# A two-graph attention kernel: edge scores computed as keys times weighted queries, with the left and right column blocks of the outer rows in one matmul

## The chip, the cores and the metric

The kernel runs on eight cores of one Trainium2 chip. Each core handles 2 of the 16 graphs with the same program and other data; there is no traffic between cores. The metric is the device time of the slowest core in microseconds, as a median of several executions.

## The reference, cut to what matters

Per graph `x` is 512 x 384 and `adj` 512 x 512. Two blocks follow each other: the first has two layers of gated edge attention, the second one soft attention layer. The change is in the scores of the first block:

```
for l in range(2):
    m_left  = einsum('bsh,oh->bso', h, W_left[l])
    m_right = einsum('bsh,oh->bso', h, W_right[l])
    u_left  = einsum('bih,bjh->bij', h, m_left)  / sqrt(384)
    u_right = einsum('bih,bjh->bij', h, m_right) / sqrt(384)
    u = u_left on and above the diagonal, u_right below it, times adj
    attention = exp(u) * adj, divided by its row sums
    h = relu(layer_norm(attention @ (h @ W_lin[l].T + b_lin[l])))
```

Then `x = x + h`, another layer norm, and a softmax attention of the second kind (`_L1_gnn_ref`) with its own left, right and self values. `u_left[i, j]` can be read as h_i · (W_left h_j) or as (W_left^T h_i) · h_j; both give the same number.

## The kernel before, in words

All matmuls of this part are in fp32r, and each product is made of three (`mm3`, L715): high part by high part, high by low, low by high. A tensor X has therefore two tiles, X_hi and X_lo. In `pe.matmul(dst, a, b)` a is the stationary operand (128 x 128, loaded into the array) and b the moving one; in a profile row `score<-ht_hi,mix` names the moving operand first.

The program works in passes s = 0..5: 0 and 1 are layer 0 of graph 0 and 1, 2 and 3 are layer 1 of the two, 4 and 5 the second block. Passes 0 to 3 are the ones that matter here. In each of them TensorE (PE) runs, in the order in which the code is written:

1. `mix_keys` "ml" and "mr" (L762): the weighted features, 27 matmuls of 512 columns each, into `ring` banks. ScalarE (ACT) rounds each bank into the high part of the tile `mix` (L512), VectorE (DVE) makes the low part (L1293, semaphore `mixed_lo`). In passes 1 and 2 `context(s-1)` (48 matmuls of 386 columns) follows, in pass 3 `context(2)` stands between "ml" and "mr".
2. `edge_scores_first` (L920): scores of row blocks J = 0 and 1. A row block J is 128 keys j, its columns are the 512 queries i; `edge_left` makes the columns up to the diagonal, `edge_right` those from the diagonal on.
3. `values` (L792, 36 matmuls of 384 columns, not in pass 0), `transposes` of the next pass' features (L897, 12 matmuls of 128 columns).
4. `edge_scores` (L937) for J = 2 and J = 3; each waits for `masked` of row block J-2, whose score banks it overwrites. In pass 3 the transposes stand between J = 2 and J = 3.
5. The next pass' `mix_keys` "ml", which waits for `ht_hi_done` and `ht_lo_done` of the new features (L505 on ACT, L1277 on DVE); after pass 3 it is `values(4, "hl")` (L790 and L801) that waits for all three `ht_lo_done`, and then `context(3)`, which waits for the last low part of the values (L397 on POOL, GpSimd).

DVE's `mask_of(s, J)` (L1322) waits for `score_full`, merges the two triangles of the diagonal block with a predicated copy (L1335) and multiplies by the adjacency (L1337 or L1340, and L1343). ACT's `exp_of` (L536), POOL's `weights_of` (L409) and the splits of the weights (L565, L403) follow. On DVE the order is fixed by the code too: in pass 3 it is `edge_rows(2)`, the scale chain with `mixed_lo_of(3, "mr", ...)` between its steps, `residual(2)`, `mask_of(3, 0)`, `pre_norm(4)`, `mask_of(3, 1)`, `features(4)`.

The column counts before: `edge_left` is 256, 256, 384, 512 columns for J = 0..3, `edge_right` 512, 384, 256, 256, because no matmul is made narrower than MIN_N = 256. Every count is run 9 times (three contraction blocks k, three products).

Of the kernel before, what the change touches and what calls it, by code (L numbers as in the profile page):

```python
# [23 lines left out]
I32 = mybir.dt.int32  # L24
ALU = mybir.AluOpType
# [4 lines left out]
P = 128  # L30
B, S, H = 16, 512, 384
BC = B // CORES
NB = S // P
NC = H // P
# [3 lines left out]
ROOT_H = float(H) ** -0.5  # L38
MIN_N = 256
# [55 lines left out]
def mixed_number(s, name, k):  # L95

    return 6 * s + (NC if name == "mr" else 0) + k
# [11 lines left out]
def gnn_kernel(nc, x_in, adj_in, adjt_in, w_in, vec_in, lnab_in, out):  # L109
    with ExitStack() as ctx:  # L110
        def sb(name, shape, dt=F32):
            return ctx.enter_context(nc.sbuf_tensor(name, shape, dt))

        def sem(name):
            return ctx.enter_context(nc.semaphore(name))
# [3 lines left out]
        score = [ctx.enter_context(nc.psum_tensor(f"score{k}", [P, 512], F32)) for k in range(4)]  # L119
# [10 lines left out]
        mix = sb("mix", [P, 4 * NC * S], F32R)  # L130
        ml_hi, ml_lo, mr_hi, mr_lo = (
            mix[:, q * NC * S:(q + 1) * NC * S].rearrange("p (c s) -> p c s", c=NC) for q in range(4))
        hl_hi = [sb(f"hl_hi{x}", [P, NB, VW], F32R) for x in range(2)]
        hl_lo = [sb(f"hl_lo{x}", [P, NB, VW], F32R) for x in range(2)]
        hr_hi, hr_lo = ([r.rearrange("p (b v) -> p b v", b=NB) for r in pair]
# [5 lines left out]
        adjn = [sb(f"adjn{x}", [P, NB * H]) for x in range(2)]  # L141
        hs = [adjn[x][:, :].rearrange("p (b v) -> p b v", b=NB) for x in range(2)]
        AT = [sum(S - P * k for k in range(J)) for J in range(NB + 1)]
# [25 lines left out]
        low = sb("low", [P, P])  # L169
# [33 lines left out]
        mixed_lo = sem("mixed_lo")  # L203
# [23 lines left out]
        score_full = sem("score_full")  # L227
        upper_full = sem("upper_full")
        upper_copied = sem("upper_copied")
        masked = sem("masked")  # L230
# [17 lines left out]
        def count(s, k, per=NB):  # L248
            return s * per + k + 1
# [41 lines left out]
        def weight_split(s, J):  # L291

            if (s, J) in DVE_SPLITS:
                return weight_lo_dve, DVE_SPLITS.index((s, J)) + 1
            return weight_lo, count(s, J) - sum((s, J) > d for d in DVE_SPLITS)
# [418 lines left out]
        def _(pe):  # L714
            def mm3(dst, a, b, start, stop):  # L715
                pe.matmul(dst, a[0], b[0], start=start, stop=False)  # L716
                pe.matmul(dst, a[0], b[1], start=False, stop=False)  # L717
                return pe.matmul(dst, a[1], b[0], start=False, stop=stop)  # L718

            def feat(s, k, lo, hi):  # L720
                return ht_hi[s % 2][:, k, lo:hi], ht_lo[s % 2][:, k, lo:hi]
# [160 lines left out]
            def transposes(s):  # L882
# [4 lines left out]
                for b in order:  # L887
# [4 lines left out]
                    for k in range(NC):  # L892
# [7 lines left out]
                        if b == order[-1]:  # L900
                            m.then_inc(ring_full, 1)

            def edge_left(s, J, ks):

                lw = max(MIN_N, (J + 1) * P)
                for k in ks:
                    mm3(score[2 * (J % 2)][:, 0:lw], (ml_hi[:, k, J * P:(J + 1) * P], ml_lo[:, k, J * P:(J + 1) * P]),
                        feat(s, k, 0, lw), k == 0, k == NC - 1)

            def edge_right(s, J, ks):  # L910

                rl = min(S - MIN_N, J * P)
                for k in ks:
                    m = mm3(score[2 * (J % 2) + 1][:, rl:S],
                            (mr_hi[:, k, J * P:(J + 1) * P], mr_lo[:, k, J * P:(J + 1) * P]),
                            feat(s, k, rl, S), k == 0, k == NC - 1)
                    if k == NC - 1:
                        m.then_inc(score_full, 1)

            def edge_scores_first(s):  # L920

                for J in range(2):
                    if s > 0:

                        pe.wait_ge(masked, count(s, J) - 2)
                    edge_left(s, J, range(NC))
                if s == 0:
                    pe.wait_ge(mixed_lo, mixed_number(s, "mr", NC - 1) + 1)
                    for J in range(2):
                        edge_right(s, J, range(NC))  # L930
                    return
                for k in range(NC):
                    pe.wait_ge(mixed_lo, mixed_number(s, "mr", k) + 1)
                    for J in range(2):
                        edge_right(s, J, [k])

            def edge_scores(s, J):  # L937

                pe.wait_ge(masked, count(s, J) - 2)
                edge_left(s, J, range(NC))  # L940
                edge_right(s, J, range(NC))

            def soft_scores(s):

# [39 lines left out]
            for s in range(4):  # L984
                mix_keys(s, "ml", 0)
                if s == 3:
                    context(2)
                mix_keys(s, "mr", 1)
                if 0 < s < 3:
                    context(s - 1)  # L990

                pe.wait_ge(mixed_lo, mixed_number(s, "ml", NC - 1) + 1)
                edge_scores_first(s)
                if s > 0:
                    values(s, "hl", 2)
                if s < 3:
                    transposes(s + 1)
                edge_scores(s, 2)
                if s == 3:
                    transposes(4)  # L1000
                edge_scores(s, 3)
# [32 lines left out]
        def _(dve):  # L1034
            chain = {"n": 0}

            def mark(ins):

                ins.then_inc(dve_chain, 1)
                chain["n"] += 1  # L1040
                return chain["n"]
# [280 lines left out]
            def mask_of(s, J):  # L1322

                x = s % 2
                left, right = score[2 * (J % 2)], score[2 * (J % 2) + 1]
                lo, hi = J * P, (J + 1) * P
                t = td[:, J, :]
                dve.wait_ge(score_full, count(s, J))
                if s > 0:

                    dve.wait_ge(*weight_split(s - 1, J))
                elif J == 0:

                    dve.wait_ge(first_w_lo, NC)
                mark(dve.copy_predicated(right[:, lo:hi], low[:, :].bitcast(I32), left[:, lo:hi]))  # L1335
                if J > 0:
                    dve.scalar_tensor_tensor(t[:, 0:lo], left[:, 0:lo], ROOT_H, adjt[x][:, J, 0:lo], ALU.mult, ALU.mult)  # L1337
                    rest = slice(lo, S)
                else:
                    dve.scalar_tensor_tensor(t[:, P:S], right[:, P:S], ROOT_H, adjn[x][:, P:S], ALU.mult, ALU.mult)  # L1340
                    rest = slice(0, P)
                dve.wait_ge(dve_chain, chain["n"])
                dve.scalar_tensor_tensor(t[:, rest], right[:, rest], ROOT_H,  # L1343
                                         adjn[x][:, AT[J]:AT[J] + rest.stop - rest.start],
                                         ALU.mult, ALU.mult).then_inc(masked, 1)

            def weight_of(s, J):

# [65 lines left out]
            for s in range(4):  # L1414
                if s > 0:
                    mask_of(s - 1, 2)
                    mask_of(s - 1, 3)
                    if s == 3:
                        weight_by_dve(2, 3)
                mixed_lo_of(s, "ml")  # L1420
                if s == 3:
                    edge_rows(2)
                    scaling = edge_scale()
                    for b in range(NB // 2):
                        next(scaling)
                        centre(2, b)
                    next(scaling)
                    mixed_lo_of(s, "mr", [0])
                    next(scaling)
                    next(scaling)  # L1430
                    mixed_lo_of(s, "mr", [1])
                    finish(scaling)
                    for b, last in enumerate(residual(2)):
                        if b == 1:
                            mixed_lo_of(s, "mr", [2])
                        if b == 3:
                            mask_of(s, 0)
                    scaling = pre_scale(last)
                    for b in range(3):
                        next(scaling)  # L1440
                        values_bias(s, "hl", V_LIN + s // 2, [b])
                    finish(scaling)
                    pre_norm(4, xhat)
                    mask_of(s, 1)
                    values_bias(s, "hl", V_LIN + s // 2, [NB - 1])
                    features(s + 1)
                    continue
# [95 lines left out]
```

## Time and profile before

| | us |
|---|---|
| median of 3 runs | 272.09 |
| the profiled execution's own time | 272.01 |
| its span, slowest core | 270.5 |
| span, fastest core | 269.3 |
| PE busy | 252.3 |
| DVE busy | 169.4 |
| POOL busy | 122.3 |
| ACT busy | 110.2 |

The span runs from the first to the last instruction that the profiler sees on that core; the execution's own time has 1.5 us more around it. A matmul's duration in a row runs up to its modelled end and overlaps with the next one; what a matmul costs when PE is never idle is the distance from its start to the next start.

### The profile page before, as it was taken

What the parts mean: (1) busy time and instruction counts of PE and PEld (TensorE: products, weight loads), DVE (VectorE), ACT (ScalarE), POOL (GpSimd) and SP (SyncE); (2) the same over time, 40 slices, a digit from 0 to 9 for tenths busy, and PEclk for the clock granted to TensorE, in tenths of its full rate; (3) what the DMA queues carried; (4) which work ended last, traced back from release to release, by engine and by line L of the source; (5) the groups of instructions that cost most, each with busy time, mean ns of one, the idle gap of its engine ahead of it and who ended that gap; (6) DMA issues with size and microseconds to landing.
All of it is one profiled execution on the core that took longest, in us unless ns stands there. A gap on an engine that the chain in (4) does not pass through costs nothing.

```text
span 270.5 us, 4912 instructions; the slowest of 8 cores (269.3 to 270.5 us)
## 1 busy us (share of the span) xinstructions
PE 252.3 (93%) x1438; PEld 236.1 (87%) x1438; DVE 169.4 (63%) x508; ACT 110.2 (41%) x201; POOL 122.3 (45%) x136
## 2 busy tenths in 40 slices
PE   5899999999999999999999999999999999999910
PEld 5788699889999889999898999999998999999910
DVE  1648834145648143749437888937967667855895
ACT  2462325553176522275633218732445654224110
POOL 2197007744069800066540625995319643502470
PEclk9999999999999999999999999999999999999995
DMA  6997005924100300000011000000000000000302
GB/s 147 283 298 225 0 4 99 310 87 122 46 2 0 87 0 2 1 2 1 0 44 47 0 0 2 1 0 2 0 0 6 0 0 2 1 2 0 116 30 87
DMA packets 8697, 13.94 MB, mean 52 GB/s; under 512 B 736, under 2 KB 7136, under 8 KB 8672
## 3 DMA queue, kind: packets, MB, share of 16 engines
q1 hardware_dynamic: 8240, 13.05, 16.7%
q10 hardware_dynamic: 432, 0.59, 0.7%
q8 instruction: 12, 0.20, 0.3%
q14 instruction: 13, 0.11, 0.1%
HBM read 12.06 MB, written 1.57 MB: 50 GB/s over the span
## 4 chain that ended last, share of the span: by engine, by line
PE 82%; DVE 8%; issue 5%; DMA 2%; POOL 1%; DVEq 0%; ACT 0%; ACTq 0%; POOLq 0%
PE ring L716 15%; PE ring L718 15%; PE ring L717 15%; PE score L717 7%; PE score L716 7%; PE score L718 7%; PE ring L897 2%; PE ring L772 2%; PE ring L773 2%; PE ring L776 2%; DMA xres<-in_x 2%; PE ring L790 2%; PE score L975 1%; PE ring L822 1%; POOL w_lo L439 1%
## 5 line engine op out<-in xcount | busy, mean ns | idle before, releaser
L409 POOL TENSOR_TENSOR td<-td,adjt 128x512 f32<-128x512 f32 x13 | 16.6, 1292 | 64.5 <-ACT td L536 64.5
L403 POOL TENSOR_TENSOR d_lo<-td,d_hi 128x512 fp32r<-128x512 f32 (+1 forms) x22 | 30.2, 1393 | 14.9 <-ACT d_hi L565 14.9
L716 PE MATMUL ring<-w_hi,ht_hi 128*128 128x384 f32 x96 | 32.3, 337 | 0.0
L718 PE MATMUL ring<-w_hi,ht_lo 128*128 128x384 f32 x96 | 32.3, 337 | 0.0
L717 PE MATMUL ring<-w_lo,ht_hi 128*128 128x384 f32 x96 | 32.3, 336 | 0.0
L716 PE MATMUL score<-ht_hi,mix 128*128 128x256 f32 (+2 forms) x96 | 31.4, 327 | 0.0
L717 PE MATMUL score<-ht_lo,mix 128*128 128x256 f32 (+2 forms) x96 | 31.1, 324 | 0.0
L718 PE MATMUL score<-ht_hi,mix 128*128 128x256 f32 (+2 forms) x96 | 30.9, 322 | 0.0
L1293 DVE TENSOR_TENSOR mix<-ring,mix 128x512 fp32r<-128x512 f32 x24 | 15.8, 687 | 23.4 <-ACT mix L512 23.2
L716 PE MATMUL ring<-hl_hi,d_hi 128*128 128x386 f32 x84 | 28.6, 341 | 0.0
L718 PE MATMUL ring<-hl_hi,d_lo 128*128 128x386 f32 x84 | 28.5, 340 | 0.0
L717 PE MATMUL ring<-hl_lo,d_hi 128*128 128x386 f32 x84 | 28.5, 339 | 0.0
L390 POOL TENSOR_TENSOR w_lo<-w_stage,w_hi 128x384 fp32r<-128x384 f32 x21 | 21.3, 1045 | 7.7 <-ACT w_hi L498 7.7
L512 ACT ACTIVATE mix<-ring 128x512 fp32r<-128x512 f32 x24 | 13.5, 599 | 24.6 <-PE ring L718 15.7
L565 ACT ACTIVATE d_hi<-td 128x512 fp32r<-128x512 f32 (+1 forms) x24 | 15.7, 667 | 15.6 <-POOL td L409 7.5
L716 PEld LDWEIGHTS score<-ht_hi,mix 128*128 128x128 f32 x96 | 18.0, 188 | 1.2
L717 PEld LDWEIGHTS score<-ht_lo,mix 128*128 128x128 f32 x96 | 18.1, 188 | 1.1
L718 PEld LDWEIGHTS score<-ht_hi,mix 128*128 128x128 f32 x96 | 18.1, 188 | 1.1
L571 ACT ACTIVATE xhat<-ring,small 128x384 f32<-128x384 f32 x16 | 9.3, 581 | 23.3 <-DVE small L1128 23.3
L718 PEld LDWEIGHTS ring<-w_hi,ht_lo 128*128 128x128 f32 x96 | 18.0, 188 | 0.0
L716 PEld LDWEIGHTS ring<-w_hi,ht_hi 128*128 128x128 f32 x96 | 18.0, 188 | 0.0
L717 PEld LDWEIGHTS ring<-w_lo,ht_hi 128*128 128x128 f32 x96 | 18.0, 188 | 0.0
(184 smaller groups left out, 629.5 us busy)
## 6 DMA issues: line engine op xcount, KB each, us to landing
w_stage<-in_w SPq DMA_DIRECT2D x7, 576.0 KB, 4.9
adjt<-in_adjt SPq DMA_DIRECT2D x2, 1024.0 KB, 9.8
xres<-in_x SPq DMA_DIRECT2D x6, 192.0 KB, 9.0
vec<-in_vec SPq DMA_DIRECT2D x1, 960.0 KB, 11.1
out<-xres SPq DMA_DIRECT2D x1, 768.0 KB, 3.8
out<-xres SPq DMA_DIRECT2D x4, 192.0 KB, 1.9
adjt<-in_w SPq DMA_DIRECT2D x1, 576.0 KB, 9.0
vec<-in_vec SPq DMA_DIRECT2D x1, 576.0 KB, 11.9
```

What stands on the lines that cost most here:

```text
L390: pool.tensor_tensor(w_lo[:, n % 3, k, :], stage_of(n)[:, k, :], w_hi[:, n % 3, k, :].bitcast(F32), ALU.subtract).then_inc(w_lo_done, 1)
L403: pool.tensor_tensor(d_lo[:, J, 0:w], td[:, J, 0:w], d_hi[:, J, 0:w].bitcast(F32), ALU.subtract).then_inc(weight_lo, 1)
L409: pool.tensor_tensor(td[:, J, 0:S], td[:, J, 0:S], adjt[s % 2][:, J, :], ALU.mult).then_inc(weight_done, 1)
L512: act.activation(hi[:, k, :], bank(name, s, k)[:, :], ACT.Copy).then_inc(mixed_hi, 1)
L565: act.activation(d_hi[:, J, 0:w], td[:, J, 0:w], ACT.Copy).then_inc(weight_hi, 1)
L571: act.activation(rows_of[q][:, b, :], bank("c", q, b)[:, 0:H], ACT.Copy, scale=rden[:, b:b + 1]).then_inc(context_read, 1)
L716: pe.matmul(dst, a[0], b[0], start=start, stop=False)
L717: pe.matmul(dst, a[0], b[1], start=False, stop=False)
L718: return pe.matmul(dst, a[1], b[0], start=False, stop=stop)
L772: pe.matmul(bank(name, s, c)[:, :], w[0], high, start=k == 0, stop=False)
L773: pe.matmul(bank(name, s, c)[:, :], w[1], high, start=False, stop=False)
L1293: dve.tensor_tensor(lo[:, k, :], bank(name, s, k)[:, :], hi[:, k, :].bitcast(F32), ALU.subtract).then_inc(mixed_lo, 1)
```

## The change

- The stationary operand of every edge score matmul is now the feature block J (`edge_block`, a slice of `ht`), the moving one the weighted features `ml` or `mr` (in `mix`). `W_left` and `W_right` of both layers are handed over untransposed by the host, so that `mix` holds W^T h.
- Since both `ml` and `mr` are now moving operands against the same stationary block, the new `edge_pair` makes, for J = 0, left block 0 and right block 0 in one matmul of 2 x 128 columns, and the same for J = 3 with blocks 3. Its moving operand is two runs of 128 columns, `2 * NC * S` elements apart (`both_mixed`).
- Column counts after: `edge_left` 256, 384, 384 for J = 1, 2, 3; `edge_right` 384, 384, 256 for J = 0, 1, 2; `edge_pair` 256 for J = 0 and for J = 3. Each again 9 times.
- `edge_scores_first` starts with the left part of J = 1 only and waits for `masked` of block 3 of the pass before at once; then, for each k, it waits for `mixed_lo` of mr k and issues pair 0, right 0, right 1. Pass 0 now does this too; before it waited for all of mr.
- `mask_of` takes the two halves of the diagonal block from where they now lie: for J = 0 both in score0, for J = 3 both in score3. Its last instruction covers 128 columns for J = 0 and 3 and the same columns as before for J = 1 and 2, so DVE runs the same number of instructions of the same sizes.

PE in pass 1, the scores of J = 0 and 1: one contraction block k of the right parts. Before:

```order
L716 MATMUL score1<-ht_hi1,mix 128x512 [waits mixed_lo]
L717 MATMUL score1<-ht_lo1,mix 128x512
L718 MATMUL score1<-ht_hi1,mix 128x512
L716 MATMUL score3<-ht_hi1,mix 128x384
L717 MATMUL score3<-ht_lo1,mix 128x384
L718 MATMUL score3<-ht_hi1,mix 128x384
```

After, the same place:

```order
L717 MATMUL score0<-mix,ht_hi1 128x256 [waits mixed_lo]
L718 MATMUL score0<-mix,ht_hi1 128x256
L719 MATMUL score0<-mix,ht_lo1 128x256
L717 MATMUL score1<-mix,ht_hi1 128x384
L718 MATMUL score1<-mix,ht_hi1 128x384
L719 MATMUL score1<-mix,ht_lo1 128x384
L717 MATMUL score3<-mix,ht_hi1 128x384
L718 MATMUL score3<-mix,ht_hi1 128x384
L719 MATMUL score3<-mix,ht_lo1 128x384
```

The 512-column group on score1 is a 384-column one now, and in front of it there is a 256-column group, the pair, which takes the place of the left part of J = 0.

PE in pass 0, the scores of J = 3 (left part into score2, right part into score3), where the left-out rows are the other two blocks k. Before:

```order
L716 MATMUL score2<-ht_hi0,mix 128x512 [waits masked]
L717 MATMUL score2<-ht_lo0,mix 128x512
L718 MATMUL score2<-ht_hi0,mix 128x512
...
L716 MATMUL score3<-ht_hi0,mix 128x256
L717 MATMUL score3<-ht_lo0,mix 128x256
L718 MATMUL score3<-ht_hi0,mix 128x256
```

After:

```order
L717 MATMUL score2<-mix,ht_hi0 128x384 [waits masked]
L718 MATMUL score2<-mix,ht_hi0 128x384
L719 MATMUL score2<-mix,ht_lo0 128x384
...
L717 MATMUL score3<-mix,ht_hi0 128x256
L718 MATMUL score3<-mix,ht_hi0 128x256
L719 MATMUL score3<-mix,ht_lo0 128x256
```

The left part has 384 columns in place of 512; the 256-column group is the pair now.

```diff
+        both_mixed = mix[:, :].rearrange("p (side half c s) -> p side half c s", side=2, half=2, c=NC)
...
+            def edge_block(s, J, k):
+                return feat(s, k, J * P, (J + 1) * P)
+
             def edge_left(s, J, ks):
-                lw = max(MIN_N, (J + 1) * P)
+                w = {0: 0, 1: 2 * P, 2: 3 * P, 3: 3 * P}[J]
                 for k in ks:
-                    mm3(score[2 * (J % 2)][:, 0:lw], (ml_hi[:, k, J * P:(J + 1) * P], ml_lo[:, k, J * P:(J + 1) * P]),
-                        feat(s, k, 0, lw), k == 0, k == NC - 1)
+                    mm3(score[2 * (J % 2)][:, 0:w], edge_block(s, J, k), (ml_hi[:, k, 0:w], ml_lo[:, k, 0:w]),
+                        k == 0, k == NC - 1)
+
+            def edge_pair(s, J, ks):
+                dst = score[0][:, 0:2 * P] if J == 0 else score[3][:, 2 * P:S]
+                pair = [both_mixed[:, :, half, :, J * P:(J + 1) * P] for half in range(2)]
+                for k in ks:
+                    m = mm3(dst.rearrange("p (side i) -> p side i", side=2), edge_block(s, J, k),
+                            (pair[0][:, :, k, :], pair[1][:, :, k, :]), k == 0, k == NC - 1)
+                    if J == 3 and k == NC - 1:
+                        m.then_inc(score_full, 1)
 
             def edge_right(s, J, ks):
-                rl = min(S - MIN_N, J * P)
+                lo = {0: P, 1: P, 2: 2 * P}[J]
                 for k in ks:
-                    m = mm3(score[2 * (J % 2) + 1][:, rl:S],
-                            (mr_hi[:, k, J * P:(J + 1) * P], mr_lo[:, k, J * P:(J + 1) * P]),
-                            feat(s, k, rl, S), k == 0, k == NC - 1)
+                    m = mm3(score[2 * (J % 2) + 1][:, lo:S], edge_block(s, J, k), (mr_hi[:, k, lo:S], mr_lo[:, k, lo:S]),
+                            k == 0, k == NC - 1)
...
             def edge_scores_first(s):
-                for J in range(2):
-                    if s > 0:
-                        pe.wait_ge(masked, count(s, J) - 2)
-                    edge_left(s, J, range(NC))
-                if s == 0:
-                    pe.wait_ge(mixed_lo, mixed_number(s, "mr", NC - 1) + 1)
-                    for J in range(2):
-                        edge_right(s, J, range(NC))
-                    return
+                if s > 0:
+                    pe.wait_ge(masked, count(s, 1) - 2)
+                edge_left(s, 1, range(NC))
                 for k in range(NC):
                     pe.wait_ge(mixed_lo, mixed_number(s, "mr", k) + 1)
-                    for J in range(2):
-                        edge_right(s, J, [k])
+                    edge_pair(s, 0, [k])
+                    edge_right(s, 0, [k])
+                    edge_right(s, 1, [k])
 
             def edge_scores(s, J):
                 pe.wait_ge(masked, count(s, J) - 2)
                 edge_left(s, J, range(NC))
-                edge_right(s, J, range(NC))
+                if J == 2:
+                    edge_right(s, J, range(NC))
+                else:
+                    edge_pair(s, J, range(NC))
...
+                own = {0: left[:, P:2 * P], 1: right[:, lo:hi], 2: right[:, lo:hi], 3: right[:, lo:hi]}[J]
+                own_left = right[:, 2 * P:3 * P] if J == 3 else left[:, lo:hi]
...
-                mark(dve.copy_predicated(right[:, lo:hi], low[:, :].bitcast(I32), left[:, lo:hi]))
+                mark(dve.copy_predicated(own, low[:, :].bitcast(I32), own_left))
```

## Rows read from the trace of the kernel before

**Rows 1.** The page's first lines: span, and busy time (share) and instructions of each engine

```profile
span 270.5 us, 4912 instructions; the slowest of 8 cores (269.3 to 270.5 us)
PE 252.3 (93%) x1438; PEld 236.1 (87%) x1438; DVE 169.4 (63%) x508; ACT 110.2 (41%) x201; POOL 122.3 (45%) x136
```

**Rows 2.** The page's chain that ended last, by engine

```profile
PE 82%; DVE 8%; issue 5%; DMA 2%; POOL 1%; DVEq 0%; ACT 0%; ACTq 0%; POOLq 0%
```

**Rows 3.** Windows: length, busy us (instructions) of PE, PEld, DVE, ACT, POOL, then clock, DMA

```profile
46.70:67.80 21.10, 21.10 (x105) 18.64 (x104) 8.99 (x24) 9.70 (x15) 11.08 (x10) 1.00 0.58 178
```

**Rows 4.** Waits of PE: engine, line, what released it; us, times, longest

```profile
PE ring L790 <- DVE ht_lo L1277: 0.4, 2, 0.2
```

**Rows 5.** Groups by form on PE: 512-column score matmuls of one of three lines

```profile
L716 PE MATMUL score<-ht_hi,mix 128*128 128x512 f32 x24 | 9.6, 398 | 0.0
```

**Rows 6.** Timeline of PE, first scores of pass 1: start, us, engine, line, shapes

```profile
67.80 0.28 PE L716 MATMUL score<-ht_hi,mix 128*128 128x256 f32 x1
...
69.93 0.40 PE L716 MATMUL score<-ht_hi,mix 128*128 128x512 f32 x1
...
70.63 0.34 PE L716 MATMUL score<-ht_hi,mix 128*128 128x384 f32 x1
...
71.16 0.40 PE L716 MATMUL score<-ht_hi,mix 128*128 128x512 f32 x1
```

**Rows 7.** Timeline of PE, pass 0

```profile
33.89 0.28 PE L716 MATMUL score<-ht_hi,mix 128*128 128x256 f32 x1
...
38.07 0.34 PE L716 MATMUL score<-ht_hi,mix 128*128 128x384 f32 x1
...
39.65 0.38 PE L897 MATMUL ring<-ident,adjn 128*128 128x128 f32 x2
...
46.71 0.40 PE L772 MATMUL ring<-ht_hi,w_hi 128*128 128x512 f32 x1
```

**Rows 8.** Timeline of DVE and ACT, pass 0

```profile
38.41 0.30 DVE L1335 COPY_PREDICATED score<-low,score 128x128 f32<-128x128 int32 x1 [2.87 <-PE score L718]
...
39.08 0.28 DVE L1343 SCALAR_TENSOR_TENSOR td<-score,adjn 128x128 f32<-128x128 f32 x1
...
43.66 1.55 ACT L505 ACTIVATE ht_hi<-ring 128x512 fp32r<-128x512 f32 x3
```

**Rows 9.** Timeline of ACT and PE, from pass 1 into pass 2

```profile
82.14 2.04 ACT L505 ACTIVATE ht_hi<-ring 128x512 fp32r<-128x512 f32 x3 [0.30 <-DVE ring L1273]
...
87.00 0.39 PE L772 MATMUL ring<-ht_hi,w_hi 128*128 128x512 f32 x1
```

**Rows 10.** Timeline of PE, pass 3 and the values after it

```profile
152.84 0.39 PE L716 MATMUL score<-ht_hi,mix 128*128 128x512 f32 x1
...
162.97 0.38 PE L897 MATMUL ring<-ident,xhat 128*128 128x128 f32 x2
...
164.20 0.48 PE L716 MATMUL score<-ht_hi,mix 128*128 128x512 f32 x1
...
167.53 0.42 PE L790 MATMUL ring<-bias_rows,minus_r 128*128 128x384 f32 x1
...
174.64 0.34 PE L716 MATMUL ring<-hl_hi,d_hi 128*128 128x386 f32 x1
```

**Rows 11.** Timeline of DVE, ACT and POOL, pass 3 and after it

```profile
151.21 0.69 DVE L1293 TENSOR_TENSOR mix<-ring,mix 128x512 fp32r<-128x512 f32 x1
...
163.13 0.56 DVE L1343 SCALAR_TENSOR_TENSOR td<-score,adjn 128x384 f32<-128x384 f32 x1
...
165.02 1.89 DVE L1277 SCALAR_TENSOR_TENSOR ht_lo<-ring,ht_hi 128x512 fp32r<-128x512 f32 x3 [0.87 <-ACT ht_hi L505]
...
163.78 0.63 ACT L536 ACTIVATE td<-td 128x512 f32<-128x512 f32 x1 [1.33 <-DVE td L1343]
...
169.05 5.02 POOL L397 TENSOR_TENSOR hl_lo<-pt,hl_hi 128x384 fp32r<-128x384 f32 x4
```

**Rows 12.** Windows of L981 alone, fp32 matmuls of 128 columns: busy PE and PEld, clock

```profile
7.00:10.00 3.00, 3.00 (x29) 3.00 (x28) 1.00 1.01 278
```

More of the change, by code:

```diff
@@ L1334, in mask_of @@
                     dve.wait_ge(first_w_lo, NC)
-                mark(dve.copy_predicated(right[:, lo:hi], low[:, :].bitcast(I32), left[:, lo:hi]))
+                mark(dve.copy_predicated(own, low[:, :].bitcast(I32), own_left))
                 if J > 0:
                     dve.scalar_tensor_tensor(t[:, 0:lo], left[:, 0:lo], ROOT_H, adjt[x][:, J, 0:lo], ALU.mult, ALU.mult)
-                    rest = slice(lo, S)
                 else:
                     dve.scalar_tensor_tensor(t[:, P:S], right[:, P:S], ROOT_H, adjn[x][:, P:S], ALU.mult, ALU.mult)
-                    rest = slice(0, P)
                 dve.wait_ge(dve_chain, chain["n"])
-                dve.scalar_tensor_tensor(t[:, rest], right[:, rest], ROOT_H,
-                                         adjn[x][:, AT[J]:AT[J] + rest.stop - rest.start],
-                                         ALU.mult, ALU.mult).then_inc(masked, 1)
+                if J in (0, 3):
+                    dve.scalar_tensor_tensor(t[:, lo:hi], own, ROOT_H, adjn[x][:, AT[J]:AT[J] + P],
+                                             ALU.mult, ALU.mult).then_inc(masked, 1)
+                else:
+                    dve.scalar_tensor_tensor(t[:, lo:S], right[:, lo:S], ROOT_H, adjn[x][:, AT[J]:AT[J + 1]],
+                                             ALU.mult, ALU.mult).then_inc(masked, 1)
             def weight_of(s, J):
@@ L1520 @@
     f = np.ascontiguousarray
-    w = f(np.stack([np.swapaxes(np.asarray(m), 0, 1) for m in (
-        L0_gnn_W_left[0], L0_gnn_W_right[0], L0_gnn_W_lin[0],
-        L0_gnn_W_left[1], L0_gnn_W_right[1], L0_gnn_W_lin[1],
-        L1_gnn_W_left, L1_gnn_W_right, L1_gnn_W_self)]).reshape(3, 3, H, H))
+    w = f(np.stack([np.asarray(m) for m in (
+        L0_gnn_W_left[0], L0_gnn_W_right[0], np.swapaxes(np.asarray(L0_gnn_W_lin[0]), 0, 1),
+        L0_gnn_W_left[1], L0_gnn_W_right[1], np.swapaxes(np.asarray(L0_gnn_W_lin[1]), 0, 1),
+        *(np.swapaxes(np.asarray(m), 0, 1) for m in (L1_gnn_W_left, L1_gnn_W_right, L1_gnn_W_self)))]).reshape(3, 3, H, H))
     vec = np.stack([np.asarray(v) for v in (
```

## The prediction

> **What bounds the kernel now.** I read the page first: PE is busy 252.3 of 270.5 us, the next engine DVE 169.4 [rows 1], and the chain that ended last is PE for 82% [rows 2]. Then the windows by stage: from the start of pass 1's "ml" to its first score matmul PE is busy for 21.10 of 21.10 us at clock 1.00 [rows 3], and the other stages of passes 0 to 3 look the same. The waits of PE say it from the other side: behind the start-up, the last one is 0.4 us in two pieces, at L790, for the low parts of the features [rows 4]. So from 33.9 us on PE streams, and a column that it doesn't stream is time, as long as what it waits for still comes early enough. I therefore need two things: the price of a column, and the slack in front of each wait.
>
> **The price of a column.** A matmul's duration overlaps with the next (a 512-column one is shown with 398 ns [rows 5]), so I take distances between starts [rows 6]. Eighteen 256-column matmuls take 69.93 - 67.80 = 2.13 us, 0.118 each. Three of 512 take 70.63 - 69.93 = 0.70, 0.233 each. Three of 384 take 71.16 - 70.63 = 0.53, 0.177 each. So 128 columns cost 0.057 to 0.059 us between any two of these sizes; a step of 256 columns isn't yet held up by its weight load.
>
> **What is removed.** Per pass, by size of the matmul: before, 18 of 512, 18 of 384, 36 of 256; after, none of 512, 36 of 384, 36 of 256. Both have 72 matmuls and 72 weight loads. Eighteen matmuls become 128 columns shorter, nine of them in the right part of J = 0 and nine in the left part of J = 3; over four passes that is 72, the same 72 that the profile counts as 24 for each of three lines [rows 5]. 72 x 0.057 = **4.1 us**: 0.51 us in the first half of each pass' scores and 0.51 in J = 3.
>
> The Trainium skill has a measured spacing that speaks against this sum (TensorE: Matmul & The Clock Gate, "Back-to-back issue gap"): in a sustained stream of weight load and matmul, about 81 ns for 128 columns and 131 ns for 512. By it 128 columns are worth 17 ns, and the change 1.2 us, giving 270.8. This trace disagrees, with 0.233 us for 512 and 0.118 for 256, and the measurement decides.
>
> **What is exchanged at no cost.** Stationary and moving operand change places: each tile is still 128 x 128 on one side, and both were loaded or streamed before, from the same kind of tile. I put this at nothing. The host's arrays keep their shape, so the weight DMAs are the same. DVE has the same instructions with the same sizes; only the diagonal copy finds both halves in one bank for J = 0 and 3. The rows don't show such a copy in one bank; the one over two banks takes 0.30 us [rows 8], and should the other take double, 0.30 more, it would fit into the slack of pass 0 worked out next, barely. I take zero.
>
> **What is new: the pair.** 72 matmuls have a moving operand of two separate runs of 128 columns. No matmul of the trace has one. From below its price is 0.118 us, that of 256 columns in one run. From above: each run as dear as a whole 128-column instruction of the transposes, twelve of which lie between 162.97 and 164.20 [rows 10], 0.103 each, so 0.206 a pair. The farthest row is the fp32 matmuls at the start, about 0.11 us a record [rows 12] and two records for 128 columns, so 0.44 for 256. I take 0.118: the operand has the same 256 fp32r columns, and the jump between the runs comes once.
>
> **The waits, pass by pass**, with about 0.1 us from an end to its waiter (DVE ends L1343 at 163.13 + 0.56 = 163.69, ACT starts at 163.78 [rows 11]).
>
> Pass 0. The first scores start at 33.89 [rows 7]. After: 9 x 0.118 for the left part, then three groups of 0.35 + 0.53 + 0.53, so they end near 39.18 where it was 39.65. But J = 0 is now finished one 384-column group (0.53) before that end, at 38.65, not at 38.07, so its mask comes 0.58 later. It took from 38.41 to 39.08 + 0.28 = 39.36 [rows 8], now to 39.94. J = 2 starts at 39.18 + 1.22 for the transposes = 40.40, so 0.46 us of slack stay, less 0.1. ACT's `ht_hi` ends at 43.66 + 1.55 = 45.21 [rows 8], at worst 0.58 later for its last piece; PE comes at 46.71 - 1.02 = 45.69 [rows 7], and needs the first of three pieces then. No wait. Gain 1.02.
>
> Passes 1 and 2. The mask of J = 0 is covered by `values` (36 x 0.177 = 6.4 us). The features of the next pass are anchored to the transposes, which PE now ends 0.51 earlier; behind them PE has 0.51 less. From pass 1 into pass 2 `ht_hi` ends at 82.14 + 2.04 = 84.18 where PE wants it from 87.00 [rows 9], so 2.8 us of slack shrink to 2.3. Gain 1.02 each.
>
> Pass 3. Here DVE's work hangs on `context(2)`, from the "mr" part to `mask_of(3, 1)` almost without a gap, and so stays where it is while PE comes earlier. Its times in the old clock:
> - The last `mixed_lo` of mr ends at 151.21 + 0.69 = 151.90 [rows 11]. PE asked for it at 152.84 [rows 10]; now the left part is 9 x 0.118 shorter and two pairs (2 x 0.35) stand ahead, and the two right parts of J = 0 are 6 x 0.057 shorter: 152.84 - 1.06 + 0.70 - 0.34 = 152.14. That is 0.14 us after the operand is there. No wait, but nearly.
> - J = 3 started at 164.20. Ahead of it PE is 0.51 earlier, 163.69, but `masked` of J = 1 ends at 163.69 [rows 11] and releases at 163.79: 0.1 us given back.
> - J = 3 takes 0.51 less than its 3.33 us [rows 10], so it ends at 166.61. Then `values(4, "hl")` wants all three low parts. They follow ACT's exp at 163.78 [rows 11], which hangs on the same mask, and end at 165.02 + 1.89 = 166.91. With 0.1 for the way and the 0.08 that L790 adds, PE starts at 167.09, where it was 167.53. Of 1.02 us only 0.44 are left.
> - `context(3)` follows 7.11 us later, at 174.20 (before 174.64 [rows 10]); POOL's last value part ends at 169.05 + 5.02 = 174.07 [rows 11]. Just in time.
>
> Behind pass 3 nothing changes and everything hangs on PE's `context(3)`, so the gain goes through to the end. **Sum: 3 x 1.02 + 0.44 = 3.5 us.** The profiled execution took 272.01, 0.08 off the median, so I predict 268.5.
>
> **The rivals.**
> - *All of it is delivered (267.9)*: if DVE's chain in pass 3 moves up too. Against it: no row there shows DVE waiting for PE.
> - *More waits than I see (269 to 271)*. The thin places are named: J = 0's mask in pass 0, mr in pass 3, POOL's 174.07. A copy in one bank of 0.6 us, or each core's own scatter, turns them into waits of some tenths; all four passes losing the J = 3 half gives 272.0 - 2.0 = 270.0.
> - *The pair is dear (slower than before)*. One mechanism: PE reads a moving operand of two runs more slowly. At 0.206 us it adds 72 x 0.088 = 6.3, giving 274.8; at the fp32 price of 0.44, 72 x 0.32 = 23, giving 292. It decides from 0.118 + 3.5 / 72 = 0.167 us per pair on. For it: nothing in this trace. Against it: 128 columns in a row are long beside one jump. The Trainium skill has a sentence for it (Advanced Engine Details and Errata, "PSUM Cachelines"): any non-contiguous access pattern significantly slows matmuls, and every two consecutive elements should be contiguous. By the first half the pair is slow; by the second it isn't. No row here shows which.
> - *It doesn't do what it says (272)*: if a step were held by its weight load, fewer columns would change nothing. Rows 6 speak against it, as 256 columns step at half of 512.
>
> **How the numbers follow.** A change of 2% is 5.4 us, about what a measurement of this kernel is counted as telling from none; even the full 4.1 stays under it. Chances: the sum with pass 3's loss (268.0 to 269.0) 0.58; all delivered 0.13; more waits 0.17; the pair dear but under 0.24 us 0.05; the pair dearer than that 0.02; no effect 0.02; more than 5.4 us gained, for which I have no mechanism, 0.03. The range of 8 in 10 takes the first two and nearly all of the third, with 0.7 us below the full delivery for the rounding of the prices: 267.2 to 270.8. Faster by over 2% 0.03, within 2% 0.94, slower by over 2% 0.03.
>
> **What would show it.** In the profile after: 512-column score matmuls gone, 384-column ones 48 a line; the distance of starts within a pair 0.118 us; pass 0 from first score to the next "ml" 11.8 us (12.82 before); a PE wait for DVE's mask ahead of J = 3 in pass 3 of about 0.1 us, and one of about 0.4 at L790 for `ht_lo`; the stretches after `context(3)` as long as before. Wrong would make it a pair step above 0.13, a mask copy that takes longer than 0.30 us, or DVE's pass 3 chain starting earlier against `context(2)`.

## The result, and the profile after

| | before | after |
|---|---|---|
| median, us | 272.11 | 268.70 (268.45 to 268.75) |
| profiled execution, span of the slowest core | 270.5 | 267.2 |
| span, fastest core | 269.3 | 266.1 |
| PE busy | 252.3 | 248.7 |

The ratio to before is 0.9871, interval 0.9858 to 0.9883: 3.4 us faster, where 3.5 was predicted (268.5). By the bound of 2% this counts as no change, though the interval is clear of 1. One execution of the kernel before here (298.5 us), and one beside e2 and e5 to e7 (300.8 us), ran in a slower state: the medians count them (without them 272.09 and 271.71), the ratios do not.

The page of the kernel after, its span and busy line, which answer to [rows 1]; the chain, to [rows 2]:

```profile
span 267.2 us, 4911 instructions; the slowest of 8 cores (266.1 to 267.2 us)
...
PE 248.7 (93%) x1438; PEld 235.3 (88%) x1438; DVE 169.8 (64%) x508; ACT 110.0 (41%) x201; POOL 122.2 (46%) x136
...
PE 84%; DVE 5%; issue 4%; DMA 4%; ACT 1%; DVEq 0%; SPq 0%; ACTq 0%
```

PE is 3.6 us less busy and still the chain; the other engines are as busy as before. The groups by form on PE, which answer to [rows 5] (mean ns of one stands behind the busy time):

```profile
L717 PE MATMUL score<-mix,ht_hi 128*128 128x384 f32 x48 | 16.5, 343 | 0.0
...
L717 PE MATMUL score<-mix,ht_hi 128*128 128x256 f32 x48 | 13.4, 279 | 0.0
```

No score matmul of these passes has 512 columns any more; a line has 48 with 384 columns where it had 24. The timeline of PE at the start of pass 1, answering to [rows 6]:

```profile
66.74 0.28 PE L717 MATMUL score<-mix,ht_hi 128*128 128x256 f32 x1
...
67.82 0.28 PE L717 MATMUL score<-mix,ht_hi 128*128 128x256 f32 x1
67.93 0.28 PE L718 MATMUL score<-mix,ht_hi 128*128 128x256 f32 x1
68.05 0.28 PE L719 MATMUL score<-mix,ht_lo 128*128 128x256 f32 x1
68.17 0.33 PE L717 MATMUL score<-mix,ht_hi 128*128 128x384 f32 x1
```

The nine matmuls of the left part go first, then the first pair's three, at 67.82, 67.93 and 68.05: 68.17 - 67.82 = 0.35 us for three, 0.117 each. Two runs of 128 columns stream like one of 256.

Pass 0, from its first score to the next pass' "ml", answering to [rows 7]:

```profile
33.86 0.28 PE L717 MATMUL score<-mix,ht_hi 128*128 128x256 f32 x1
...
45.66 0.40 PE L773 MATMUL ring<-ht_hi,w_hi 128*128 128x512 f32 x1
```

The stretches between marks, from the timelines of PE on the profiled core of each kernel (first score matmul of a pass to the next pass' "ml"; in pass 3 to the first bias matmul of the values and to the first matmul of `context(3)`):

| stretch, us | before | after | gain | predicted |
|---|---|---|---|---|
| pass 0 | 12.82 | 11.81 | 1.01 | 1.02 |
| pass 1 | 19.20 | 18.14 | 1.06 | 1.02 |
| pass 2 | 19.09 | 18.05 | 1.04 | 1.02 |
| pass 3, to the values | 19.28 | 19.10 | 0.18 | 0.44 |
| pass 3, to `context(3)` | 26.39 | 26.21 | 0.18 | 0.44 |
| from `context(3)` to the end | 95.83 | 95.91 | -0.08 | 0 |

The mask of J = 0 in pass 0, which the pair makes later, in the timeline of DVE, answering to [rows 8]:

```profile
38.92 0.30 DVE L1350 COPY_PREDICATED score<-low,score 128x128 f32<-128x128 int32 x1 [3.41 <-PE score L719]
...
39.59 0.28 DVE L1357 SCALAR_TENSOR_TENSOR td<-score,adjn 128x128 f32<-128x128 f32 x1
```

It ends at 39.87, 6.01 us after the pass' first score at 33.86 (5.47 before).

So three passes give their full 1.02 and pass 3 gives less than half of what was left to it. Over all eight cores the medians of the stretch to `context(3)` are 26.31 before and 26.19 after (26.30 to 26.39, and 26.12 to 26.22), so the gain of pass 3 is nearer to 0.12; the experiment on the exchange will make it smaller still. The longest waits of PE after:

```profile
PE score L993 <- POOL hl_lo L386: 3.1, 1, 3.1
PE ring L791 <- DVE ht_lo L1289: 1.0, 3, 0.6
PE ring L717 <- DVE mix L1305: 0.9, 1, 0.9
```

The first is the start-up's. The second is the one of [rows 4]: it was 0.4 us in two pieces, and has a new piece of 0.6. The third lies in pass 0 ahead of the edge scores and varies from core to core (0.6 before). The timeline of PE, DVE and POOL there, answering to [rows 10, 11]:

```profile
145.09 0.28 PE L717 MATMUL score<-mix,ht_hi 128*128 128x256 f32 x1
...
160.67 0.41 PE L717 MATMUL score<-mix,ht_hi 128*128 128x384 f32 x1
...
163.28 0.28 PE L719 MATMUL score<-mix,ht_lo 128*128 128x256 f32 x1
164.19 0.41 PE L791 MATMUL ring<-bias_rows,minus_r 128*128 128x384 f32 x1 [0.63 <-DVE ht_lo L1289]
...
171.30 0.38 PE L717 MATMUL ring<-hl_hi,d_hi 128*128 128x386 f32 x1
...
159.97 0.56 DVE L1360 SCALAR_TENSOR_TENSOR td<-score,adjn 128x384 f32<-128x384 f32 x1
...
161.84 1.89 DVE L1289 SCALAR_TENSOR_TENSOR ht_lo<-ring,ht_hi 128x512 fp32r<-128x512 f32 x3 [0.85 <-ACT ht_hi L506]
...
165.85 5.01 POOL L398 TENSOR_TENSOR hl_lo<-pt,hl_hi 128x384 fp32r<-128x384 f32 x4
```

Seen from pass 3's first score, DVE's chain stands where it stood: the mask of J = 1 ends at 15.44 in both kernels (163.69 - 148.25 before, 160.53 - 145.09 after), the last low part of the features at 18.66 before and 18.64 after. PE's last score matmul would have been followed by the next at about 163.40. It starts at 164.19, though what it waits for is there at 161.84 + 1.89 = 163.73. And `context(3)` starts 0.44 us after POOL's last value part (165.85 + 5.01 = 170.86). These two gaps, both behind the end of the awaited work, are what the experiments went after. Of the two places, PE stands idle only in front of the values. In front of `context(3)` it has no idle time: the values take 171.30 - 164.19 = 7.11 us, as before, and their last matmul starts 0.18 us ahead, which is a normal step. There PE's own stream and POOL's part come together.

### The profile page after: what moved, and what is told of

Read it like the earlier page. It is cut to its first block, busy times and chain, and to the rows that moved or that the text cites. A ratio compares the mean times of both kernels' runs of the same rounds, so it can differ in the third digit from the quotient of the medians.

```text
span 267.2 us, 4911 instructions; the slowest of 8 cores (266.1 to 267.2 us)
## 1 busy us (share of the span) xinstructions
PE 248.7 (93%) x1438; PEld 235.3 (88%) x1438; DVE 169.8 (64%) x508; ACT 110.0 (41%) x201; POOL 122.2 (46%) x136
## 4 chain that ended last, share of the span: by engine, by line
PE 84%; DVE 5%; issue 4%; DMA 4%; ACT 1%; DVEq 0%; SPq 0%; ACTq 0%
PE ring L717 15%; PE ring L719 15%; PE ring L718 15%; PE score L718 6%; PE score L719 6%; PE score L717 6%; PE ring L774 3%; PE ring L773 3%; PE ring L777 3%; PE ring L898 2%; DMA td<-in_w 2%; PE ring L791 2%; PE score L987 1%; DMA xres<-in_x 1%; DVE ht_lo L1289 1%
## 5 line engine op out<-in xcount | busy, mean ns | idle before, releaser
L717 PE MATMUL score<-mix,ht_hi 128*128 128x384 f32 (+1 forms) x96 | 29.9, 311 | 0.0
L719 PE MATMUL score<-mix,ht_lo 128*128 128x384 f32 (+1 forms) x96 | 29.6, 308 | 0.0
L718 PE MATMUL score<-mix,ht_hi 128*128 128x384 f32 (+1 forms) x96 | 29.6, 308 | 0.0
L717 PEld LDWEIGHTS score<-mix,ht_hi 128*128 128x128 f32 x96 | 18.1, 188 | 0.3
L718 PEld LDWEIGHTS score<-mix,ht_hi 128*128 128x128 f32 x96 | 18.0, 188 | 0.1
L719 PEld LDWEIGHTS score<-mix,ht_lo 128*128 128x128 f32 x96 | 18.0, 188 | 0.0
```

## The experiments

The theory: PE pays per column (0.057 us for 128), wherever it doesn't wait; in pass 3 it waits, and each wait instruction that it meets idle costs it time of its own. The rivals: part of the gain comes from the exchange of the operands; pairs cost something; every column counts everywhere; the wait at the values is the bound. Of the results, the totals are medians; "values" and "context" are the times from pass 3's first score to the first bias matmul and to `context(3)` on the profiled core.

| kernel | total | before, same chip | pass 0 | values | context |
|---|---|---|---|---|---|
| a_after_again | 268.56 | 271.74 | 11.80 | 19.10 | 26.13 to 26.21 |
| e1_swap_only | 271.99 | 271.74 | 12.88 | 19.16 | 26.19 |
| e3_wide_last_pass3 | 268.60 | 271.74 | 11.80 | 19.10 | 26.21 |
| e4_waits_first | 268.53 | 271.74 | 11.81 | 18.81 | 26.17 |
| e2_split_pairs | 275.08 | 271.73 | 13.66 | 19.93 | 27.00 |
| e5_high_first | 268.69 | 271.73 | 11.81 | 18.29 | 26.27 |
| e6_high_first_waits_by_block | 267.90 | 271.73 | 11.80 | 18.30 | 25.27 |
| e7_wide_last_all | 270.19 | 271.73 | 12.35 | 19.09 | 26.19 |
| e8_wait_all_mr | 269.56 | 271.79 | 12.64 | 19.11 | 26.18 |
| e9_high_first_wide_pass3 | 268.24 | 271.79 | 11.80 | 18.81 | 25.77 |

**The changed kernel again.** No edit.

> The changed kernel once more, so that the next three are compared with it on one chip. Both theories: 268.5 to 268.8 us, ratio to before 0.987.

268.56 us, ratio 0.9882 (0.9868 to 0.9895). The eight cores of this profile give the spread of the marks: values 19.09 to 19.12, context 26.13 to 26.22.

**The exchange of operands alone.** All widths, waits and orders of the kernel before:

```diff
-                    mm3(score[2 * (J % 2)][:, 0:lw], (ml_hi[:, k, J * P:(J + 1) * P], ml_lo[:, k, J * P:(J + 1) * P]),
-                        feat(s, k, 0, lw), k == 0, k == NC - 1)
+                    mm3(score[2 * (J % 2)][:, 0:lw], feat(s, k, J * P, (J + 1) * P),
+                        (ml_hi[:, k, 0:lw], ml_lo[:, k, 0:lw]), k == 0, k == NC - 1)
```

and the same for the right part, with the weights untransposed.

> The kernel before with only the association turned round (feature block stationary, weighted features moving, weights handed over untransposed); all column counts and waits as before, no pair. Theory (only the columns count): no change, 272.0 to 272.2 us, steps of 0.118, 0.177 and 0.233 us for 256, 384 and 512 columns. Rival (part of the gain comes from which operand is stationary): 0.5 us or more faster than before.

271.99 us, ratio 1.0006 (0.9997 to 1.0015): nothing in the total. The exchange is only what makes the pair possible, and the gain is in the columns. By stretches it isn't quite nothing, and on all eight cores alike: passes 0 and 2 are 0.06 and 0.12 us longer than before (12.88, 19.21), and in pass 3 the values start 0.12 earlier (19.16). Why is open. For pass 3 this matters:

```profile
148.44 0.28 PE L716 MATMUL score<-mix,ht_hi 128*128 128x256 f32 x1
...
174.63 0.41 PE L716 MATMUL ring<-hl_hi,d_hi 128*128 128x386 f32 x1
```

With every column of the kernel before, `context(3)` starts at 26.19 here (26.17 to 26.23 over the eight cores), where the changed kernel has 26.12 to 26.22. So the fewer columns bring nothing measurable in pass 3; the 0.18 us of the table above come with the exchange alone (0.20). The fewer columns by themselves are worth 1.07, 1.08 and 1.16 us in passes 0 to 2.

**Each pair as two matmuls.**

```diff
-            def edge_pair(s, J, ks):
...
+            def edge_half(s, J, ks, side):
+                at = side * P if J == 0 else (2 + side) * P
+                dst = score[0 if J == 0 else 3][:, at:at + P]
+                hi, lo = ((ml_hi, ml_lo), (mr_hi, mr_lo))[side]
+                for k in ks:
+                    m = mm3(dst, edge_block(s, J, k), (hi[:, k, J * P:(J + 1) * P], lo[:, k, J * P:(J + 1) * P]),
+                            k == 0, k == NC - 1)
...
```

The nine left halves of J = 0 go ahead of the wait for mr, the right halves stand where the pairs stood.

> The changed kernel with each pair of 2 x 128 columns made as two matmuls of 128 columns with a weight load each (144 matmuls in place of 72). Theory (a step can't be shorter than its weight load of about 0.10 to 0.11 us, as the transposes' 0.103 shows): 0.21 to 0.22 per pair in place of 0.118, so 72 x 0.1 = 7 us, of which about 0.7 fall into waits in pass 3: 274.5 to 275.5, slower than before. Rival (a step follows its columns, 0.058 for 128): the same as the changed kernel, 268.6. Second rival (fp32r of 128 columns falls to the price of fp32, 0.22 for 128): 72 x 0.32 = 23 us, 291.

275.08 us, ratio 1.0121 (1.0103 to 1.0140), slower than before. Its timeline of PE in pass 0, the last nine halves of J = 0 before a right part follows:

```profile
34.95 0.27 PE L717 MATMUL score<-mix,ht_hi 128*128 128x128 f32 x1
35.05 0.28 PE L718 MATMUL score<-mix,ht_hi 128*128 128x128 f32 x1
35.17 0.28 PE L719 MATMUL score<-mix,ht_lo 128*128 128x128 f32 x1
...
35.84 0.28 PE L719 MATMUL score<-mix,ht_lo 128*128 128x128 f32 x1
35.95 0.39 PE L717 MATMUL score<-mix,ht_hi 128*128 128x384 f32 x1
```

A step of 128 columns is (35.95 - 34.95) / 9 = 0.111 us, nearly that of 256. Pass 0 is (13.66 - 11.80) / 18 = 0.103 us longer per pair. So the 128 diagonal columns of the second side come for 0.007 us inside a pair, and for 0.11 on their own. The kernel before would likewise have gained only 0.007 us from a matmul of 128 columns in place of its MIN_N = 256. Passes 0 to 2 give 1.86, 1.80 and 1.95 us, pass 3 only 0.79 to `context(3)` (27.00 against 26.21), since there it fills waits.

**J = 3 as wide as before, in pass 3 alone.**

```diff
-                w = {0: 0, 1: 2 * P, 2: 3 * P, 3: 3 * P}[J]
+                w = {0: 0, 1: 2 * P, 2: 3 * P, 3: S if s == 3 else 3 * P}[J]
...
-                if J == 2:
+                if J == 2 or s == 3:
                     edge_right(s, J, range(NC))
...
```

> The changed kernel, but in pass 3 alone the scores of J = 3 are as wide as before (left 512, right 256 in one run, no pair): nine matmuls have 128 columns more. Theory (in pass 3 PE waits at L791 anyway, and the four waits that stand there one after another cost 0.4 us only when they are met with PE idle): the change's narrowing there is worth nothing; from the first score of pass 3 to L791 18.9 to 19.1 us (19.10 in the changed kernel), total 268.5 to 268.7, so the same or 0.1 to 0.2 faster. Rival (columns are worth 0.057 us each time): 0.51 us slower than the changed kernel, 269.2.

268.60 against 268.56 on the same chip, and the values start at 19.10 with either width. Its end of J = 3:

```profile
163.59 0.28 PE L719 MATMUL score<-mix,ht_lo 128*128 128x256 f32 x1
164.02 0.41 PE L791 MATMUL ring<-bias_rows,minus_r 128*128 128x384 f32 x1
```

The last score matmul starts 0.43 us ahead of the values, where the changed kernel has 164.19 - 163.28 = 0.91. The wider matmuls only fill the wait, and nothing is gained or lost: the half of the change at J = 3 is worth 0.00 in this pass. The rival that each column counts everywhere, 0.51 us here, falls.

**Satisfied waits moved ahead.** In front of the values of pass 4:

```diff
+            wait_weight(4, 0)
+            pe.wait_ge(bias_ready, 1)
+            wait_bank("hl", 4, 0)
             for k in range(NC):
                 wait_feat(4, k)
-            values(4, "hl", 0)
+            values(4, "hl", 0, waited=True)
```

where `waited` leaves these three out behind.

> The changed kernel with three waits that have long been satisfied (weights, biases, bank) moved ahead of the wait for the last low part of the features, in front of the values of pass 4. Theory (each wait instruction behind the last-satisfied one costs about 0.105 us on PE's sequencer): the start of L791 comes 0.3 us earlier, 18.8 us after pass 3's first score; of this 0.1 to 0.2 arrive at the first matmul of context(3), because POOL's last value part is then what it waits for. Total 268.4 to 268.6. Rival (the 0.42 us is semaphore latency from DVE): nothing moves, 19.1 us.

```profile
163.68 0.41 PE L791 MATMUL ring<-bias_rows,minus_r 128*128 128x384 f32 x1 [0.35 <-DVE ht_lo L1292]
...
161.65 1.89 DVE L1292 SCALAR_TENSOR_TENSOR ht_lo<-ring,ht_hi 128x512 fp32r<-128x512 f32 x3 [0.85 <-ACT ht_hi L506]
```

From the last low part (161.65 + 1.89 = 163.54) to L791 it is now 0.14 us, where the changed kernel had 164.19 - 163.73 = 0.46. Three wait instructions less behind the late one give 0.32 us, 0.107 each. The profile of the changed kernel also has a record of each of the four, under PEldq, the sequencer's part for PE's weight loads (duration in ns, then the start in us): the late one, L758, then weights, biases and bank:

```profile
L758 PEldq EVENT_SEMAPHORE  x1: 51/51/51, 163.8 to 163.8; - x1
L761 PEldq EVENT_SEMAPHORE  x1: 51/51/51, 163.9 to 163.9; - x1
L796 PEldq EVENT_SEMAPHORE  x1: 51/51/51, 164.0 to 164.0; - x1
L744 PEldq EVENT_SEMAPHORE  x1: 51/51/51, 164.1 to 164.1; - x1
```

They follow each other at 0.1 us, though the last three have nothing to wait for. That settles the first gap. But `context(3)` stays at 26.17 and the total at 268.53: of the 0.1 to 0.2 us that I had expected there, nothing arrives.

**High parts first.** Block 0 of these values needs the low parts only for its last three matmuls (`values` itself then leaves the wait for `bias_ready` out):

```diff
-            for k in range(NC):
-                wait_feat(4, k)
-            values(4, "hl", 0)
+            wait_weight(4, 0)
+            pe.wait_ge(bias_ready, 1)
+            wait_bank("hl", 4, 0)
+            add_bias(4, "hl", 0, 0)
+            for k in range(NC):
+                wait_feat_hi(4, k)
+                for part in range(2):
+                    pe.matmul(bank("hl", 4, 0)[:, 0:H], feat(4, k, 0, P)[0], weight(0, k)[part], start=False, stop=False)
+            for k in range(NC):
+                wait_feat(4, k)
+                m = pe.matmul(bank("hl", 4, 0)[:, 0:H], feat(4, k, 0, P)[1], weight(0, k)[0],
+                              start=False, stop=k == NC - 1)
+            m.then_inc(ring_full, 1)
+            values(4, "hl", 0, range(1, NB))
```

> The changed kernel with block 0 of the values after pass 3 in another order: bias, the six matmuls that need only the high parts of the features, then the waits for the low parts and the other three; the waits that are long satisfied stand ahead. Theory (what counts in pass 3 is POOL's last value part, not L791): L791 starts 18.3 to 18.5 us after the first score of pass 3 (19.10 in the changed kernel), but the first matmul of context(3) stays at 26.15 (26.13 to 26.21), and the total stays at 268.5 to 268.7. Rival (L791 is the bound): 0.7 us faster, 267.9.

The values start at 18.29, 0.81 us earlier, without a wait. `context(3)` stays:

```profile
163.19 0.34 PE L791 MATMUL ring<-bias_rows,minus_r 128*128 128x384 f32 x1
...
169.98 0.34 PE L719 MATMUL ring<-w_hi,ht_lo 128*128 128x384 f32 x1
171.17 0.41 PE L717 MATMUL ring<-hl_hi,d_hi 128*128 128x386 f32 x1 [0.85 <-POOL hl_lo L398]
...
165.70 5.02 POOL L398 TENSOR_TENSOR hl_lo<-pt,hl_hi 128x384 fp32r<-128x384 f32 x4
```

The stall has moved by one stage: PE now waits 0.85 us for POOL's last value part (165.70 + 5.02 = 170.72), and starts 0.45 behind it. The second gap is of the same kind as the first. Behind the wait for POOL (L852) stand two satisfied ones, for a bank and for the weights of block 0:

```profile
L852 PEldq EVENT_SEMAPHORE  x1: 51/51/51, 170.8 to 170.8; - x1
L749 PEldq EVENT_SEMAPHORE  x1: 51/51/51, 171.0 to 171.0; - x1
L871 PEldq EVENT_SEMAPHORE  x1: 51/51/51, 171.1 to 171.1; - x1
```

So POOL's end, 25.77 us after the first score in the changed kernel, plus this 0.44 keeps `context(3)` at about 26.2, however early the values start. In the changed kernel itself the values at 19.10 plus their 7.11 us come to the same 26.21.

**Both waits taken out of the way.** As above, and `context` waits block by block:

```diff
-                pe.wait_ge(*value_low(q, "hl", NB - 1))
                 if q >= 4:
+                    pe.wait_ge(*value_low(q, "hl", NB - 1))
...
                         if q < 4 and b == 0:
+                            pe.wait_ge(*value_low(q, "hl", J))
                             pe.wait_ge(*weight_split(q, J))
```

> As e5_high_first, and context() waits for the low part of each value block in front of the first matmul that reads it, in place of the last block's in front of all. Theory: now both waits of pass 3 are gone from PE's way; context(3) starts 25.45 to 25.6 us after pass 3's first score, total 267.9 to 268.1. Rival (the next wait comes at once, for the low weights of block J = 3 from DVE, which end 26.3 after the first score): less than 0.3 us of gain, 268.4.

```profile
163.62 0.34 PE L791 MATMUL ring<-bias_rows,minus_r 128*128 128x384 f32 x1
...
170.59 0.34 PE L717 MATMUL ring<-hl_hi,d_hi 128*128 128x386 f32 x1
...
172.19 0.34 PE L717 MATMUL ring<-hl_hi,d_hi 128*128 128x386 f32 x1
...
166.12 5.00 POOL L398 TENSOR_TENSOR hl_lo<-pt,hl_hi 128x384 fp32r<-128x384 f32 x4
```

`context(3)` starts before POOL has ended (166.12 + 5.00 = 171.12) and reads the last block at 172.19. It comes 0.94 us earlier than in the changed kernel (25.27 against 26.21), more than expected (25.45 to 25.6): nothing holds PE any more, and 18.30 + 6.97 us of values make the 25.27. The total is 267.90, ratio 0.9857 (0.9841 to 0.9872). Against e5_high_first from the same chip, 268.69, that is 0.8 us. This is the fastest version of the study. No run changes the wait at `context(3)` alone; by the 7.11 us of values behind 19.10, which have no gap, I would expect nothing from it.

**Only the half of the change at J = 0.** `S if s == 3` and `s == 3` of the edit above hold for all passes.

> The changed kernel with the scores of J = 3 as wide as before in all four passes, so that only the half of the change at J = 0 is left. Theory: passes 0, 1 and 2 are 9 x 0.057 = 0.51 us longer each, pass 3 is as long as in the changed kernel (e3_wide_last_pass3 showed 19.1 us to L791 with either width): 1.5 us slower than the changed kernel, 270.1. Rival (each column counts everywhere): 2.05 slower, 270.7.

270.19 us. Passes 0 to 2 are 0.54 us longer each (12.35, 18.68, 18.59), pass 3 not at all (19.09): 1.6 us in all, where 1.5 was expected. The two halves of the change are worth about the same where PE doesn't wait (0.54 for J = 3; 0.47, 0.52 and 0.50 are left for J = 0).

**All of mr awaited at once, in pass 0.**

```diff
-                    pe.wait_ge(mixed_lo, mixed_number(s, "mr", k) + 1)
+                    pe.wait_ge(mixed_lo, mixed_number(s, "mr", NC - 1 if s == 0 else k) + 1)
```

> The changed kernel, but in pass 0 PE waits for all of mr ahead of the first pair, as the kernel before did ahead of its right parts. Theory: the last mixed_lo of mr ends 1.65 us after the first score, the left part of J = 1 is over after 1.06, so PE stands for 0.7 us: pass 0 lasts 12.5 us in place of 11.80, total 269.3. Rival (the wait is covered, since the mask chain and the features of pass 1 are what pass 0 hangs on): 11.8 us, 268.6.

```profile
35.31 0.36 PE L717 MATMUL score<-mix,ht_hi 128*128 128x256 f32 x1 [0.58 <-DVE mix L1305]
...
34.48 0.69 DVE L1305 TENSOR_TENSOR mix<-ring,mix 128x512 fp32r<-128x512 f32 x1 [1.39 <-ACT mix L513]
```

269.56 us; pass 0 lasts 12.64, 0.84 more. That is a little more than expected (12.5, 269.3): the stand is 0.73 us, and the first matmul after it takes a step of 0.20 in place of 0.12. In the kernel before this wait cost nothing, since its left parts of J = 0 and 1 took 2.13 us, and the last operand was there 1.65 us after the first score. The change has taken that cover away and at the same time split the wait, and without the split 0.8 us of the 3.4 would be gone. Here a single wait stands behind DVE's end (34.48 + 0.69 = 35.17), and PE starts 0.14 us after it.

**J = 3 wide in pass 3 again, without the waits.** The wide form of e3_wide_last_pass3 in e6_high_first_waits_by_block.

> e6_high_first_waits_by_block with the scores of J = 3 in pass 3 as wide as before. Theory: with the waits gone from behind them, these nine times 128 columns count: 0.4 to 0.5 us slower than e6_high_first_waits_by_block, L791 at 18.8 to 18.9 us after pass 3's first score, total 268.4; in e3_wide_last_pass3 they were worth 0.00. Rival: nothing again, 267.9.

`context(3)` at 25.77 against 25.27: the same nine times 128 columns, worth 0.00 with the waits, are worth 0.50 us without them. The total is 268.24 against 267.90, 0.34 us; these two come from different chips (before 271.79 and 271.73), so the mark is the better measure.

## Why the prediction was right, and where it wasn't

- *The price of a column* held: 1.01, 1.06 and 1.04 us in passes 0 to 2 where 1.02 was forecast, and 0.54 per half and pass in e7_wide_last_all.
- *The sum by the spacing of the Trainium skill* (TensorE: Matmul & The Clock Gate, "Back-to-back issue gap", 131 ns for 512 columns in a stream) gave 270.8. This case disagrees, with 0.233 us for 512 columns and a total of 268.70.
- *The exchange at nothing* held for the total (e1_swap_only), with +0.06, +0.12 and -0.12 us in passes 0, 2 and 3 inside it.
- *The pair at 0.118* held: 0.117. What the Trainium skill says of non-contiguous patterns (Advanced Engine Details and Errata, "PSUM Cachelines") did not make the pair slow. Its first half, that any such pattern slows matmuls, does not hold for this moving operand of two runs of 128 elements; the second half, which asks for two neighbours, agrees. A non-contiguous destination in PSUM was not tried.
- *The mask in pass 0* ended 0.54 us later where 0.58 was reckoned, and was covered (the mask ends at 39.87, J = 2 starts at 40.34). The diagonal copy in one bank takes 0.30 us, as over two.
- *Pass 3, the mask of J = 1*: as forecast. PE starts J = 3 at 15.58 after the first score (160.67 - 145.09), forecast 163.79 - 148.25 = 15.54.
- *Pass 3, the start of the values*: wrong in size. The step "with 0.1 for the way and the 0.08 that L790 adds" gave 0.18 us from the last low part to the first bias matmul. It is 0.46, since four waits stood there in a row and only the first was late. In the kernel before the same four waits ran while matmuls were still queued, and only 0.08 us showed; e4_waits_first laid the rest open.
- *Pass 3, `context(3)` "just in time"*: wrong too. POOL's last value part was expected to release it in 0.1 us; it takes 0.44, with two satisfied waits behind it. The margin that I had reckoned was 0.03 us. Each of the two misses would by itself have turned the 0.44 us of gain into 0.18: values that start at 19.10 reach `context(3)` at 26.21, and so does POOL. That the first term alone would not have saved it is shown: e4_waits_first and e5_high_first start the values 0.3 and 0.8 us earlier and gain nothing. By the same count pass 3 had little to give from the start: POOL's 25.82 before, plus 0.44, is 26.26, where `context(3)` started at 26.39.
- *Waits split per k in pass 0*: the prediction reckoned with them and saw "no wait", but not that the change would cost 0.8 us more without them (e8_wait_all_mr).

The total came out 0.2 us from the forecast because the mis-sized terms lay in a stretch that was worth only 0.44 us. That it came so near is in part luck: by the stretches of the two profiles the gain is 3.2 us, and the medians of the runs give 3.4. The rival with all of the gain (267.9) failed on DVE's chain, which stood still against pass 3's first score to 0.02 us.

## What to carry to other kernels

Where one engine streams without a gap, count its columns and the slack in front of every wait; the gain of a stretch is the smaller of both, and the slack is found by asking which chain the awaited work hangs on. A stall that is removed shows up at the next wait of the same engine if another engine's chain stands still behind both (0.8 us in e5_high_first), so both have to go together (e6_high_first_waits_by_block). Put waits that are long satisfied ahead of the one that is late, and ask for each block only where it is read.

## What the runs showed of the hardware that I had not expected

- A satisfied wait instruction on PE costs about 0.107 us when PE has run dry: 0.46 us from the end of the awaited work with three such waits behind the late one, 0.14 without them (e4_waits_first), and 0.14 again with a single late wait (e8_wait_all_mr). While matmuls are still queued ahead it costs nothing or little: in e5_high_first the same three stand between the last score and the first bias matmul, whose step is 163.19 - 163.07 = 0.12 us.
- In fp32r, 128 columns with their own weight load step at 0.111 us and 256 columns at 0.118. A moving operand of two runs of 128 columns costs the same as one run of 256.
